# An attention and expert block: routing work, weight subtractions and the drain in another order, the last batch loaded in four parts

**Profile.** The page is one execution under the profiler, slowest core; times in us unless marked ns, Lnnn a source line. Parts: engine busy times, 40 slices in busy tenths (PEclk is TensorE's granted clock), DMA queues, the critical chain, the costliest instruction groups (busy, mean ns, idle before and its releaser), DMA issues.

```text
span 196.2 us, 4485 instructions
## 1 busy us (share of the span) xinstructions
PE 162.2 (83%) x1027; PEld 132.8 (68%) x1027; DVE 135.1 (69%) x474; ACT 119.3 (61%) x304; POOL 110.3 (56%) x161
## 2 busy tenths in 40 slices
PE   3889999998695627999399999999999999997400
PEld 1644858486594515778299898999989999996200
DVE  1777382768578745789546877778877888872495
ACT  5146859694543323367358888888887888886300
POOL 7242999986777767775323544445544555555410
PEclk9999999999757555699969999999999999999965
DMA  4995836897111124432221221212212541040045
GB/s 150 212 322 156 251 107 203 255 383 246 54 55 46 50 78 100 112 109 83 57 54 40 58 56 56 57 54 57 54 48 57 179 141 28 28 136 14 7 147 174
DMA packets 30383, 21.96 MB, mean 112 GB/s; under 512 B 3194, under 2 KB 29189, under 8 KB 30358
## 3 DMA queue, kind: packets, MB, share of 16 engines
q1 hardware_dynamic: 26502, 16.65, 29.7%
q0 software_dynamic: 2272, 4.24, 6.6%
q10 hardware_dynamic: 1584, 0.79, 1.3%
HBM read 15.78 MB, written 6.34 MB: 113 GB/s over the span
## 4 chain that ended last, share of the span: by engine, by line
PE 67%; DVE 8%; DMA 8%; issue 5%; POOL 4%; ACT 4%; SPq 2%; DVEq 0%; POOLq 0%
PE psum L1340 8%; PE psum L1090 5%; PE psum L1329 5%; PE psum L1092 5%; PE psum L1091 5%; PE psum L1319 5%; PE psum L1331 5%; PE psum L1330 5%; PE psum L1181 4%; PE psum L1310 4%; POOL xs_rows L533 4%; PE psum L1155 4%; PE psum L1236 2%; DMA wmod<-in_L_wmod_dram 2%; DMA xg<-xs_rows 2%
## 5 line engine op out<-in xcount | busy, mean ns | idle before, releaser
L549 POOL DMA_INDIRECT y_rows<-y,xg x39 | 44.4, 1138 | 52.5 <-ACT y L715 51.4
L533 POOL DMA_INDIRECT xs_rows<-rows,pos_i x32 | 31.3, 978 | 12.1 <-issue 8.2
L902 DVE TENSOR_TENSOR h2t<-psum,rec 128x512 f32<-128x512 f32 x39 | 27.0, 692 | 15.9 <-PE psum L1092 15.6
L1329 PE MATMUL psum<-rec,zt_hi 128*128 x78 | 25.8, 331 | 0.9 <-ACT psum L709 0.9
L1340 PE MATMUL psum<-rec,st 128*128 x156 | 24.4, 279 | 0.9 <-DVE y L1074 0.9
L475 POOL TENSOR_TENSOR rec<-raw,rec 128x256 fp32r<-128x256 f32 x32 | 22.0, 724 | 1.0 <-ACT rec L623 1.0
L738 ACT ACTIVATE ht<-psum 128x256 f32<-128x256 f32 x39 | 15.0, 385 | 11.4 <-PE psum L1331 11.1
L1331 PE MATMUL psum<-rec,zt_hi 128*128 x78 | 21.9, 281 | 0.0
L1330 PE MATMUL psum<-rec,zt_lo 128*128 x78 | 21.9, 281 | 0.0
L1340 PEld LDWEIGHTS psum<-rec,st 128*128 128x128 f32 x156 | 21.0, 193 | 1.3 <-issue 1.3
L1090 PE MATMUL psum<-rec,xt 128*128 x39 | 19.9, 509 | 1.1 <-DVE h2t L902 1.1
(11 more groups left out here) (192 smaller groups left out, 369.1 us busy)
## 6 DMA issues: line engine op xcount, KB each, us to landing
xg<-xs_rows SPq DMA_DIRECT2D x39, 65.0 KB, 1.9
raw<-in_L_ffn_w_dram SPq DMA_DIRECT2D x8, 256.0 KB, 4.6
raw<-in_L_ffn_wg_dram SPq DMA_DIRECT2D x4, 512.0 KB
rec<-in_L_ffn_b_dram SPq DMA_DIRECT2D x2, 1024.0 KB, 7.0
raw<-y_rows SPq DMA_DIRECT2D x3, 512.0 KB, 4.1
x<-in_L_attn_x_dram SPq DMA_DIRECT2D x4, 256.0 KB, 4.6
rec<-in_L_ffn_w_dram SPq DMA_DIRECT2D x2, 512.0 KB, 6.3
rec<-in_L_ffn_bg_dram SPq DMA_DIRECT2D x1, 1024.0 KB, 10.6
```

Source lines behind the costliest of these rows:

```text
L533: nc.gpsimd.indirect_dma_start(xs_rows, bass.IndirectOffsetOnAxis(pos_i[:, n:n + 1].bitcast(U32), axis=0), rows[:, b % 2, j, k], None).the ...
L549: nc.gpsimd.indirect_dma_start(y_rows, bass.IndirectOffsetOnAxis(xg[:, t % XR, AT_TO:AT_TO + 1].bitcast(U32), axis=0), y[:, t % YR], None, ...
L902: vec.tensor_tensor(x12[:], psum[:, UP], b12, ALU.add).then_inc(m_x12, 1)
L1329: mm(acc, hi, w_hi, start=False, stop=False, skip_group_check=True)
```

**Starting point.**

| What | Before |
|---|---|
| median of three runs | 199.52 us (196.56 to 200.04) |
| profiled execution | 197.97 us, span 196.2 us |
| TensorE busy | 162.2 us (83%) |
| VectorE busy | 135.1 us (69%) |
| ScalarE busy | 119.3 us (61%) |
| GpSimd busy | 110.3 us (56%) |
| TensorE busy and granted clock, 60 to 65 us | 2.76 of 5.00 us, 0.65 |
| the same, 65 to 80 us | 9.25 of 15.00 us, 0.50 |
| the same, 80 to 85 us | 4.91 of 5.00 us, 0.81 |
| the same, 85 to 95 us | 9.40 of 10.00 us, 1.00 |
| the same, 95 to 100 us | 2.38 of 5.00 us, 0.90 |
| the same, 100 to 120 us | 20.00 of 20.00 us, 0.94 |
| the same, 120 to 180 us | 58.93 of 60.00 us, 1.00 |
| the same, 180 to 185 us | 3.27 of 5.00 us, 1.00 |
| TensorE busy, 185 us to the end | 0 of 11.20 us |

**Reference program.**

```python
mod = (silu(c) @ wmod).reshape(4, 6, 1, -1)
sa, ca, ga, sb, cb, gb = (mod[:, n] for n in range(6))
ga, gb = sign(ga) * max(abs(ga), 0.25), sign(gb) * max(abs(gb), 0.25)
h = layernorm(x) * (1 + ca) + sa
q, k, v = h @ Wq + bq, h @ Wk + bk, h @ Wv + bv
scores = where(causal, q @ k.T / sqrt(128), -1e30)
e = exp(scores - max(scores of the batch))
x = x + ga * (e / sum(e of the batch)) @ v
h = layernorm(x) * (1 + cb) + sb
logits = h @ gate_w + gate_b
topv, topi = top_k(logits, 2);  probs = softmax(topv)
for e in range(8):
    we = sum(probs * (topi == e))
    z = (h @ w1[e] + b1[e]) * (h @ w2[e] + b2[e])
    s = silu(z @ wg[e] + bg[e])
    out = out + we * (s @ w3[e] + b3[e])
x = x + gb * out
```

**Patch.** The routing of a batch (logits, places, probabilities) stands earlier in the streams of VectorE and TensorE, the logits have a bank of their own for batches 2 and 3, and batch 3's second normalisation moves from VectorE to ScalarE. One weight chunk is copied and subtracted before GpSimd's first normalisations, the others' copies move up on ScalarE, and the fills of row numbers move into the sends of the batch before. The table of tiles is built two tiles earlier, and the first row offset is read before the wait for the sends. In the drain TensorE runs two last products one after the other, with two tiles' results in another bank, and ScalarE's steps stand in another order. The last batch's results are loaded in four parts, two by each of two queues, and mixed part by part. The diff, cut to its core:

```diff
@@ sync
+            at = sp.value_load(rb_a[0:1, 0:1], min_val=0, max_val=E * CAP)
             for b in range(2):
                 sp.wait_ge(routed[b], 16 * J * K2)
...
-                parts = 2 if b == B - 1 else 1
+                parts = J if b == B - 1 else 1
                 n = J * K2 // parts
-                for part in range(parts):
+                for part in range(0, parts, 2):
@@ the bank of the products' result, the steps of the table, the bank of the gate
+        def y_in(t):
+            return UP if t in (NT - 3, NT - 1) else Y
-        TABLE_AT = (2, 3, 4, 6)
+        TABLE_AT = (0, 1, 2, 4)
+        def gate_in(b):
+            return 7 if b < 2 else 4
@@ gpsimd
-            refine1(2, B, 3)
-            normalise1(2)
-            normalise1(3)
...
                 for j in range(J):
+                    if j == 2 and 1 <= b < B - 1:
+                        row_to(b + 1)
                     for k in range(K2):
...
+            weights_lo(0)
+            refine1(2, B, 3)
+            normalise1(2)
+            normalise1(3)
             for b in range(2):
                 row_to(b)
-            for n in range(2 * NCH):
+            for n in range(1, 2 * NCH):
                 weights_lo(n)
-            send(0)
-            send(1)
-            for b in range(2, B):
-                row_to(b)
+            for b in range(B):
                 send(b)
@@ scalar, attention
             qk_round(0, 1)
+            weights_hi(0)
             ht_take(1)
             guess1(2, B, 3)
-            weights_hi(0)
-            for b in range(B + 2):
-                if 2 <= b <= B:
+            weights_hi(1)
+            for b in range(B + 1):
+                if b == 2:
+                    weights_hi(7)
+                if b >= 2:
                     h2t_take(b - 2)
...
+                if b == 1:
+                    weights_hi(4)
                 if b + 1 < B:
                     qk_round(b + 1, 0)
                     qk_round(b + 1, 1)
-                if b == 2:
-                    weights_hi(6)
                 if b < B:
                     exps(b)
+                if b == 0:
+                    weights_hi(2)
                 if b + 2 < B:
                     ht_take(b + 2)
-                for n in ((1, 2, 3), (4,), (7,), (), (), ())[b]:
-                    weights_hi(n)
-                if 1 <= b < B:
+                if b == 0:
+                    weights_hi(3)
+                if b == 1:
+                    weights_hi(5)
+                if b >= 2:
+                    h2_take(b - 2)
+                    gap_exp(b - 2)
+                if b >= 1:
                     normalise2(b - 1)
                 if b == 1:
-                    weights_hi(5)
...
+                    weights_hi(6)
+            h2t_take(B - 1)
+            xt_round(0)
+            h2_take(B - 1)
+            xt_round(1)
+            gap_exp(B - 1)
@@ scalar, the last tiles
+            act.wait_ge(m_s, NT - 1)
+            bias_g(NT - 1)
+            weight(NT - 4)
+            st_take(NT - 2)
+            weight(NT - 3)
+            silu(NT - 1)
+            st_take(NT - 1)
+            weight(NT - 2)
+            weight(NT - 1)
+            for r in range(YR):
+                act.wait_ge(scattered[r], 16 * len(range(r, NT, YR)))
+            for j in range(1, J, 2):
+                at = (B - 1) * J * K2 + j * K2
+                nc.scalar.dma_start(ysb[:, at:at + K2], y_v[:, at:at + K2]).then_inc(y_loaded[B - 1 + j], 16)
             for b in range(B - 1):
                 act.wait_ge(out_ready, b + 1)
                 nc.scalar.dma_start(out_v[:, b], x[:, b]).then_inc(out_stored, 16)
@@ vector, attention
                 if b == 0:
                     v_take(0)
-                if b + 1 < B:
+                if b < 2:
                     v_take(b + 1)
-                if 2 <= b < B + 2:
-                    logits_take(b - 2)
-                if b == B - 1:
-                    positions(b - 2)
-                    probs(b - 2)
-                    first_tiles()
+                if b >= 2:
+                    logits_begin(b - 2)
+                if b == B:
+                    refine2_begin(B - 1)
+                    refine2_end(B - 1)
+                if b >= 2:
+                    logits_end(b - 2)
+                if b == 2:
+                    v_take(B - 1)
+                if b == B + 1:
+                    expert.load(0)
+                    xt_rest(0)
+                    xt_rest(1)
                 if b < B:
                     dve.wait_ge(total_ready, b + 1)
                     vec.reciprocal(rinv[:], psum[:, 6, tiny:tiny + 1]).then_inc(rinv_ready, 1)
-                if b == 2:
+                if b >= 2:
+                    probs(b - 2)
                     positions(b - 2)
-                    probs(b - 2)
+                if b == B - 1:
+                    first_tiles_begin()
+                if b == B:
+                    first_tiles_end()
...
-            mix(B - 1, 0, J // 2)
-            mix(B - 1, J // 2, J)
+            for j in range(J):
+                mix(B - 1, j, j + 1)
@@ tensor
                 for j in range(J):
-                    if b == B - 1 and j == J - 2:
+                    if (b, j) in ((2, 3), (3, 2)):
                         rank(b - 2)
+                    if (b, j) == (3, 3):
+                        turn_x2(b - 1)
...
+                if b == B - 1:
+                    gate(b - 2)
+                turn_max(b)
+                if b == 1:
+                    turn_x(B - 1)
+                if b == 2:
+                    gate(b - 2)
+                spread_max(b)
...
+                if i < NT and has(i - 4):
+                    down(i - 4)
+                if i == NT:
+                    down(NT - 4)
+                    down(NT - 3)
+                if i > NT:
+                    down(i - 3)
```

More of the change, by code:

```diff
@@ L254, in adaln_block @@
         logits_ready = sem("logits_ready")
+        topi_ready = sem("topi_ready")
         member_ready = sem("member_ready")
@@ L269, in adaln_block @@
         spare_stored = sem("spare_stored")
+        cmp_ready = sem("cmp_ready")
         first_ready = sem("first_ready")
@@ L293, in adaln_block @@
         m_y = sem("m_y")
-        y_loaded = [sem(f"y_loaded{n}") for n in range(B + 1)]
+        y_loaded = [sem(f"y_loaded{n}") for n in range(B - 1 + J)]
         out_ready = sem("out_ready")
@@ L403, in _ @@
                         load_y(b)
-                start = rb_a[0:1, t:t + 1] if t < EARLY else rb[0:1, t - EARLY:t - EARLY + 1]
-                at = sp.value_load(start, min_val=0, max_val=E * CAP)
+                if t >= 1:
+                    start = rb_a[0:1, t:t + 1] if t < EARLY else rb[0:1, t - EARLY:t - EARLY + 1]
+                    at = sp.value_load(start, min_val=0, max_val=E * CAP)
                 if t >= XR:
@@ L413, in _ @@
             for n in range(2):
-                sp.wait_ge(out_ready, B + n)
+                sp.wait_ge(out_ready, B - 1 + (n + 1) * J // 2)
                 half = slice(n * J // 2, (n + 1) * J // 2)
@@ L673, in _ @@
             qk_round(0, 1)
+            weights_hi(0)
             ht_take(1)
             guess1(2, B, 3)
-            weights_hi(0)
-            for b in range(B + 2):
-                if 2 <= b <= B:
+            weights_hi(1)
[3 more added lines that the diff above has]
+                if b >= 2:
                     h2t_take(b - 2)
-                if 1 <= b <= B:
+                if b >= 1:
                     guess2(b - 1)
+                if b == 1:
+                    weights_hi(4)
                 if b + 1 < B:
@@ L684, in _ @@
                     qk_round(b + 1, 1)
-                if b == 2:
-                    weights_hi(6)
                 if b < B:
                     exps(b)
+                if b == 0:
+                    weights_hi(2)
                 if b + 2 < B:
                     ht_take(b + 2)
-                for n in ((1, 2, 3), (4,), (7,), (), (), ())[b]:
-                    weights_hi(n)
-                if 1 <= b < B:
-                    normalise2(b - 1)
+                if b == 0:
+                    weights_hi(3)
                 if b == 1:
@@ L698, in _ @@
                     h2_take(b - 2)
[L699 to L704, removed]
-                    gap_exp(b - 2)
+                    gap_exp(b - 2)
+                if b >= 1:
+                    normalise2(b - 1)
+                if b == 1:
[5 more added lines that the diff above has]
+            gap_exp(B - 1)
             nc.scalar.preload_act_table_set("silu_and_others")
@@ L719, in _, with st_take, silu @@
             act.wait_ge(g_cleared, 1)
-            for i in range(NT + 4):
+            def st_take(t):
+                act.wait_ge(m_st_ps, t + 1)
+                ac(st[:, t % 2], psum[:, ST, 0:F], ACT.Copy).then_inc(m_st, 1)
+            def silu(t):
+                act.wait_ge(m_g_ps, t + 1)
+                ac(s, psum[:, G, 0:F], ACT.Silu).then_inc(m_s, 1)
```

(76 more changed lines are left out.)

**After the run.** Faster: a run takes 3.6% less time than it did.

The kernel after takes 190.63 us (median of four runs, 190.06 to 190.97) against 199.29 us before (median of four, 196.56 to 200.04). The ratio is 0.9635 with a 95% interval of [0.9521, 0.9748]; it leaves out, as slow runs, those of before that lie over 1.5% above its fastest (199.52 and 200.04 us). The two profiled executions have spans of 196.2 and 189.2 us, so 7.0 us are to be found in their traces.

A forecast was written before the change was run, and what follows sets the result against it. The prediction took GpSimd's row sends to bound tile 0, the table tile 9, and scatters and mixing the drain. Gains of 3.0 + 2.2 + 0.7 + 1.6 = 7.5 us took 199.5 to 192.0 us, range 188.5 to 196.0.

The forecast's parts named there:

- Tile 9: TensorE's 2.85 us wait for tile 9's rows: earlier table and row iotas inside the sends remove all but 0.6, 2.2 us.
- The clock: TensorE's clock around tile 9, shown at 0.90 and 0.94: its return gives perhaps 0.7 us.
- Tile 0: Start of the tiles, behind GpSimd's row sends: first send about 3 us sooner, tile 0 moves by as much, 3.0 us.
- The drain: End of the kernel: better order of the last four scatters saves about 2 us, counted as 1.6 us in all.
- the smaller operations: VectorE's mix behind the last load: twelve smaller operations replace six, one reason the drain counts 1.6 us, not about 2.
- The way to a slower kernel: Late weight chunk's copy on ScalarE delays batch 0's routing and batch 3's attention; mixing adds 1 us: about 201.5 us; slower 0.05.
- The 7.5 us: Whole kernel's predicted gain: 3.0 (tile 0) + 2.2 (tile 9's wait) + 0.7 (clock) + 1.6 (drain).

**Why the time came out near the prediction, and one step of it failed.**

**The main cause is the table of tiles, built two tiles earlier.** Before, SyncE could not load tile 9 until VectorE had written the table's second half at 94.83 us; TensorE stood 2.85 us and then ran at a mean granted clock of 0.66 for 5 us. With the table alone moved in the kernel before, the kernel took 194.1 us, 0.983 of its time; with the table alone put back in the kernel after, the time rose from 190.6 to 195.2 us. In both pairs the two tiles around the wait took 4.82 us with the early table and 9.7 us without it. That is 4.9 of the 7.0 us between the two profiled executions.

**Tile 9: right mechanism, mis-sized term.** The prediction counted 2.2 us of wait and 0.7 us of clock, 2.9 us together; it measured 4.9. It left 0.6 us of the wait standing, and there was none. The clock was the larger error: 5 us at 0.66 instead of 1.00 are worth 5 x 0.34 = 1.7 us of full-speed work, not 0.7. The figures it started from would have given as much: 5 us at 0.90 and 20 us at 0.94 lack 0.5 and 1.2 us. Wait and clock make 4.55 of the 4.9 us; no run shows where the rest lies.

**Tile 0: the step that failed.** The prediction held that the first row send would come 3 us sooner and that tile 0 "moves by as much". In the profiled execution the send moved 1.09 us and tile 0's first sum 0.22 us. The first part varies by about a microsecond from trace to trace: with the old order of the routing (three traces) the send started at 48.05 to 48.56 us and the sum at 75.59 to 76.44, with the new one (five traces) at 45.95 to 47.15 and 74.68 to 75.98. No pair of them gives 3 us at the sum.

The send came too late because little was taken out of its way. Batch 0's logits started 0.97 us sooner, but from them to the first send it took 5.83 us, against 5.95 before. The V of batch 3, moved behind the logits, still stands ahead of the places, since TensorE's count of places had to wait for it and stood idle 1.08 us until then. The probabilities stood ahead of the residual already before (46.95 and 47.04 us). And VectorE's small difference of the two best logits took 1.61 us instead of 0.17 while GpSimd subtracted; before, three operations had lost 1.2 us there in the same way.

Tile 0 also had a second condition that the prediction did not look for: batch 3's attention, gate and logits, which stand ahead of it in the streams of TensorE and VectorE. Once the rows came sooner, the chain of waits ran through these, and the sends were off it. The run that put the routing and the subtractions back in the old order shows it from the other side: its first send started 1.50 us later than in the kernel after, and its tile 0 came 0.21 us sooner.

**The routing's move was still worth something, by another way.** With the routing and the subtractions in the old order and everything else of the change kept, the kernel took 193.3 us, 2.6 us more than after; the profiled executions differ by 1.3 us. Of that, batch 3's places standing between tiles 0 and 1 again cost 0.5 us up to tile 7 in the trace of a run with these alone put late; its time, 190.9 us, cannot be told from that of the kernel after. Tiles 9 to 38 take 70.1 to 70.2 us in the five kernels with the new routing and 70.8 to 70.9 us in the three with the old one, and nearly all of the difference lies in two places: the step from tile 15 to 16 (2.62 to 2.88 us against 2.41 to 2.43) and the steps from tile 24 to 27 (7.6 to 7.7 us against 7.2 to 7.3). No run here isolates that 0.7 us, and its cause stays open, as does the 1.0 us by which four of the five runs of the kernel with the routing put back were longer than its profiled one, at a lower clock.

**The drain: right in its order, wrong in its parts.** The prediction counted 2 us for the order of the drain and took off 0.4 for the smaller operations, 1.6 us net. The traces show 1.18: with the old drain order put back the stretch behind the last tile's sum grew by 1.71 us and the kernel took 191.8 us; with the last batch loaded by one queue and mixed in two parts that stretch shrank by 0.59 and the kernel took 189.2 us. So the four parts lost time. VectorE was busy with the other three batches until the load had all but landed, the two-part form waited only 0.22 us for it, and twelve operations of 0.29 us with their gaps took 3.49 us where six of 0.43 took 2.60.

**The way to a slower kernel occurred in its smaller half only.** The prediction feared that the copy of the last weight chunk would delay batch 0's routing and that the twelve mixing steps would cost 1 us. The copy did stand ahead of the transposed rows on ScalarE, but ScalarE was idle 0.81 us behind it, waiting for TensorE's transposes. The twelve mixing steps did lengthen the end, by the 0.59 us above.

**The sum came out close by luck.** The 7.5 us were near the 7.0 of the traces because the 2.8 us that did not appear at tile 0 and the 0.4 us at the drain were nearly made up by 2.0 us more at tile 9 and by 0.7 us in the later tiles, which the prediction had not counted. The 192.0 us were also taken from 199.5 us, 1.5 us above the profiled execution of 197.97; from that one the same sum leads to 190.5 us, next to the measured 190.63.

**What to carry to other kernels.**

A transfer with several conditions is gated by the last one only: list them with their times, and ask of each gain which condition will be last next. Here a table of 30 numbers decided when tile 9 came, and the 32 row sends, the last of which started 2.28 us sooner, did not: with the table late TensorE waited 2.85 us behind the later sends and 2.86 behind the earlier ones. A stall of TensorE was paid twice, 2.85 us as the wait and 1.7 as the low clock behind it. When an operation is moved out of the way, look also at what shares a bank with it: the V of batch 3 stayed ahead of the first send through the bank of the places. Smaller parts help only where the engine behind the load is waiting for it; if it is busy, they cost time, as half the columns take more than half as long (0.69, 0.43 and 0.29 us for 512, 256 and 128).

**What the runs showed of the hardware.**

The small VectorE operation `gap`, which subtracts 128x4 values from 128x4 others, all in SBUF, took 1.48 to 1.62 us when GpSimd was in its run of subtractions and 0.17 us when it was not. In the kernel after it ended at 43.36 us and GpSimd's run at 43.34; with the old drain it ended at 42.58 and the run at 42.55; with two parts at 42.37 and 42.34. So in these it was through only when GpSimd was, while `max` just ahead of it took its usual 0.38 us for four. The Trainium skill, "SBUF — State Buffer", section "SBUF: two separate sides", states that a VectorE operation with two SBUF inputs and a GpSimd operation that reads SBUF share a pair of ports, that the one which starts first holds the pair for its whole instruction, and that the other blocks. The traces agree that it blocks. They also show it blocked for longer than one instruction: GpSimd's took 0.72 us each on average, and the wait was about twice that. It is no rule that the whole run is waited for: in the kernel before, three such operations took 0.70, 0.62 and 0.48 us instead of 0.23, 0.19 and 0.15 and had ended by 45.69 us, while GpSimd's run lasted to 46.36. What decides between the two is not shown.
